# Dispatch softmax of a mixture stage: one exponential behind a subtracted maximum, and normalised rows moved to Pool

## The edit

The maximum of each group is subtracted by VectorE, which writes the difference to D1, and one in-place exponential follows over all 512 columns. VectorE sums the groups of D1 before its reciprocal. The rows xn of chunks 1 to 3 are computed by Pool, each directly before its gain, and no longer by ScalarE. Waits are adapted to this.

```diff
         def gain(pl, a):
+            if a:
+                pl.wait_ge(s["f_nb"], a + 1)
+                if a == 1:
+                    pl.wait_ge(ts["pe_t"], 2 * (STEPS + 4))
             for t in range(TPC):
-                pl.wait_ge(s["f_xn"], TPC * a + t + 1)
+                n = TPC * a + t
+                if a:
+                    pl.tensor_scalar(xn[:, a % 2, t, :], X[:, n, :], lnx[:, 1, n:n + 1], lnx[:, 2, n:n + 1], ALU.mult, ALU.add
+                                     ).then_inc(s["f_xn"], 1)
+                pl.wait_ge(s["f_xn"], n + 1)
...
         def disp(ac, a):
             ac.wait_ge(s["f_mxt"], a + 1)
-            if a:
-                ac.wait_ge(s["f_dtr"], a)
-            for g in range(8):
-                ac.activation(D1[:, g * GT:(g + 1) * GT], MM[0][:, g * GT:(g + 1) * GT], ACT.Exp,
-                              bias=sm1[:, a % 2, NMXD, g:g + 1], accum_out=sm1[:, a % 2, ZD, g:g + 1]).then_inc(s["f_d"], 1)
+            ac.activation(D1[:], D1[:], ACT.Exp).then_inc(s["f_d"], 1)
...
         def max_disp(dv, a):
             p = a % 2
             dv.wait_ge(s["f_lt"], a + 1)
-            if a >= 2:
-                dv.wait_ge(s["f_d"], 8 * (a - 1))
-            link(dv.tensor_reduce(sm1[:, p, MXD, :], MM[0][:].rearrange("p (g t) -> p g t", g=8), AX.X, ALU.max))
-            dv.tensor_scalar(sm1[:, p, NMXD, :], sm1[:, p, MXD, :], -1.0, None, ALU.mult).then_inc(s["f_mxt"], 1)
+            m0 = MM[0][:].rearrange("p (g t) -> p g t", g=8)
+            link(dv.tensor_reduce(sm1[:, p, MXD, :], m0, AX.X, ALU.max))
+            if a:
+                dv.wait_ge(s["f_dtr"], a)
+            dv.tensor_tensor(D1[:].rearrange("p (g t) -> p g t", g=8), m0, sm1[:, p, MXD, :].unsqueeze(2).broadcast_to([P, 8, GT]),
+                             ALU.subtract).then_inc(s["f_mxt"], 1)
...
         def by_slot(pe, a):
             pe.wait_ge(s["f_hlo"], 2 * (a + 1))
             if a:
-                pe.wait_ge(s["f_d"], 8 * a)
+                pe.wait_ge(s["f_mxt"], a)
...
             @block.scalar
             def _(ac):
-                rows(ac, 1)
                 disp(ac, 0)
                 comb(ac, 0)
...
                     ac.copy(E1T[:, a * CH:(a + 1) * CH], MM[2][:]).then_inc(s["f_e1t"], 1)
-                    if a + 2 < NC:
-                        rows(ac, a + 2)
...
                     link(dv.reciprocal(rz1[:, TPC * a:TPC * (a + 1)], sm1[:, p, Z, 0:TPC]))
-                    dv.wait_ge(s["f_d"], 8 * (a + 1))
+                    dv.wait_ge(s["f_d"], a + 1)
                     if a >= 2:
                         dv.wait_ge(s["sq_ok"], 8 * (a - 1))
+                    link(dv.tensor_reduce(sm1[:, p, ZD, :], D1[:].rearrange("p (g t) -> p g t", g=8), AX.X, ALU.add))
                     dv.reciprocal(sm1[:, p, RZ, :], sm1[:, p, ZD, :]).then_inc(s["f_z"], 1)
```

More of the change, by code:

```diff
@@ L1186, in rows @@
             ac.wait_ge(s["f_nb"], a + 1)
-            if a >= 2:
-                ac.wait_ge(s["f_xg"], TPC * (a - 1))
-            else:
-                ac.wait_ge(ts["pe_t"], 2 * (STEPS + 3 + a))
+            ac.wait_ge(ts["pe_t"], 2 * (STEPS + 3 + a))
             for t in range(TPC):
@@ L1608, in _ @@
                 for a in range(NC):
-                    pe.wait_ge(s["f_d"], 8 * (a + 1))
+                    pe.wait_ge(s["f_d"], a + 1)
                     if a:
```

## The computation

```python
xn = _l2norm(x) * scale * gamma_in          # x: layer-normed tokens, groups of 64
phi = _l2norm(slots1) * scale               # 8*16 = 128 slots
logits1 = jnp.einsum('bGgd,esd->bGges', xg, phi)
disp1 = jax.nn.softmax(logits1, axis=2)     # per slot, over the 64 tokens of a group
comb1 = jax.nn.softmax(logits1.reshape(b, G, g, E1 * S1), -1)   # per token, over the slots
slots = jnp.einsum('bGgd,bGges->bGesd', xg, disp1)
yn = _l2norm(slots) * scale * gamma2[None, None, :, None, :]
```

## Baseline

| what | us |
|---|---|
| median of 3 runs | 743.71 (742.99 to 743.89) |
| the profiled execution: its time / its span | 742.32 / 740.6 |
| TensorE matmul busy | 633.0 (85%) |
| VectorE busy | 456.4 (62%) |
| ScalarE busy | 373.8 (50%) |
| Pool busy | 291.6 (39%) |

### Its profile

How to read it: one execution, slowest core, us unless ns; L and a number is a source line. 1 busy time by engine, 2 the same in 40 slices (tenths; PEclk the granted TensorE clock), 3 DMA queues, 4 the chain that set the end, 5 groups by cost and what they waited for, 6 DMA issues and landing times.

```text
span 740.6 us, 11310 instructions
## 1 busy us (share of the span) xinstructions
PE 633.0 (85%) x3966; PEld 536.9 (73%) x3966; DVE 456.4 (62%) x1061; ACT 373.8 (50%) x944; POOL 291.6 (39%) x294
## 2 busy tenths in 40 slices
PE   1469998999899989798777777787998999999995
PEld 1358776878687868688666676556776799999992
DVE  5697897798879798557664664444666233233333
ACT  1775656566657666236655787353565232222220
POOL 6886576556745665534644221121000011111110
PEclk9977998999999989689997999996999799999998
DMA  6600000000000000000000200244100399999952
GB/s 121 165 0 1 1 28 32 12 2 27 32 12 7 1 0 1 1 0 1 1 1 0 65 1 1 64 129 181 53 2 1 115 278 326 307 330 300 326 172 97
DMA packets 24024, 59.20 MB, mean 80 GB/s; under 512 B 5664, under 2 KB 12960, under 8 KB 23968
## 3 DMA queue, kind: packets, MB, share of 16 engines
q1 hardware_dynamic: 19616, 53.70, 22.4%
q0 software_dynamic: 4352, 4.77, 3.3%
HBM read 53.70 MB, written 1.57 MB: 75 GB/s over the span
## 4 chain that ended last, share of the span: by engine, by line
PE 54%; DVE 14%; ACT 12%; POOL 10%; issue 8%; DMA 2%; SPq 0%; ACTq 0%; POOLq 0%; DVEq 0%
PE mm L175 12%; PE mm L1735 8%; PE op L1753 6%; DVE uc L789 5%; PE mm L1741 5%; PE op L175 4%; PE op L1721 2%; PE mm L929 2%; PE op L1723 2%; DVE sl2T L1570 1%; ACT uc L518 1%; ACT xn L385 1%; ACT u L514 1%; POOL rs L255 1%; PE mm L1703 1%
## 5 line engine op out<-in xcount | busy, mean ns | idle before, releaser
L1364 POOL DMA_DIRECT2D oall<-osb x32 | 22.2, 693 | 192.9 <-DVE osb L1583 191.0
L789 DVE SCALAR_TENSOR_TENSOR uc<-u,pc,uc 128x512 f32<-128x512 f32 (+1 forms) x96 | 82.5, 873 | 19.1 <-ACT uc L518 16.8
L1591 DVE SCALAR_TENSOR_TENSOR ac<-mm,b1b,gl 128x128 f32<-128x128 f32 x128 | 36.1, 344 | 91.3 <-ACT gl L1461 91.3
L1461 ACT ACTIVATE gl<-mm,b1b 128x128 f32<-128x128 f32 x128 | 36.5, 368 | 97.7 <-PE mm L1741 97.7
L175 PE MATMUL mm<-uchi,whi_z 128*128 128x512 f32 (+1 forms) x160 | 72.2, 451 | 13.6 <-ACT y L549 9.3
L175 PE MATMUL mm<-uchi,wlo_z 128*128 128x512 f32 (+1 forms) x160 | 69.0, 431 | 0.0
L385 ACT ACTIVATE xn<-X,nb,rs 128x192 f32<-128x192 f32 x80 | 37.3, 538 | 59.2 <-POOL nb L258 59.1
L1735 PE MATMUL mm<-sl2T,w1b 128*128 128x128 f32 x512 | 63.9, 279 | 1.5 <-DVE sl2T L1570 1.5
L1735 PEld LDWEIGHTS mm<-sl2T,w1b 128*128 128x128 f32 x512 | 62.6, 196 | 2.0 <-DVE sl2T L1570 1.9
L296 POOL TENSOR_TENSOR sglo<-sig,sghi 128x512 fp32r<-128x512 f32 x16 | 21.0, 1311 | 76.3 <-ACT sghi L533 76.2
L1753 PE MATMUL op<-w2b,ac 128*128 128x192 f32 x256 | 50.2, 339 | 0.4 <-DVE ac L1591 0.4
(11 more groups left out here) (273 smaller groups left out, 1679.8 us busy)
## 6 DMA issues: line engine op xcount, KB each, us to landing
w1b<-w SPq DMA_DIRECT2D x32, 768.0 KB, 8.5
w2b<-w SPq DMA_DIRECT2D x32, 384.0 KB, 4.9
wsl<-wsl SPq DMA_DIRECT2D x8, 576.0 KB, 4.3
b2b<-b SPq DMA_DIRECT2D x32, 96.0 KB, 6.7
oall<-osb POOLq DMA_DIRECT2D x32, 96.0 KB, 7.3
wst_z<-wz SPq DMA_DIRECT2D x4, 576.0 KB, 4.8
wst_u<-wu SPq DMA_DIRECT2D x4, 384.0 KB, 3.6
out<-X SPq DMA_DIRECT2D x8, 192.0 KB, 1.9
```

The costliest lines, as they stand in the source:

```text
L789: dv.scalar_tensor_tensor(out=o, in0=u[r, p, h, :, k:k + S], scalar=pc[r, l, h, W1 + k - 1:W1 + k], in1=o, op0=ALU.mult, op1=ALU.add).then ...
L1461: ac.activation(gl[:, n % 2, c, :], MM[2 * (n % 2) + 1][:, c * P:(c + 1) * P], ACT.Gelu_apprx_tanh, bias=b1b[:, k, HID // P + c:HID // P + ...
L1591: dv.scalar_tensor_tensor(out=ac2[:, n % 2, c, :], in0=MM[2 * (n % 2)][:, c * P:(c + 1) * P], scalar=b1b[:, k, c:c + 1], in1=gl[:, n % 2, ...
```

## A guess before measuring

The prediction took the four-chunk loop to be bound by latency, one chain mostly through VectorE, not ScalarE. Sum 3.0 plus subtraction 1.5 less rows 1.0 made 3.5 us more: 747.2 us, range 744.8 to 749.2.

## Timing with the edit

The edit cost 0.77% of the run time.

The changed kernel took 749.74 us (749.27 to 751.82 in five runs) against 743.89 us of the kernel before, a ratio of 1.0077 with a 95% interval of 1.0051 to 1.0103: 5.85 us slower. One of the five executions of the kernel before took 907.88 us; the ratio is without it. The profiled execution of the changed kernel took 751.82 us, with a span of 750.1 us; over the span TensorE's matmuls were busy 639.8 us, VectorE 462.3, ScalarE 361.9 and Pool 299.0 us, and the mean granted clock was 0.923.

The account below looks back on a forecast made before the run.

Parts of the forecast that it names:

- Eight exponentials off ScalarE give nothing.: First-level loop over four chunks: eight short exponentials per chunk leave ScalarE, but none stands in the chain; they give nothing.
- The sum stands in the chain in all four passes, 0.75 us each.: VectorE's sum over D1, between the reciprocals and the copies to DT: about 0.75 us per pass, 3.0 us added.
- The subtraction costs 0.5 us in three passes, against 1.0 us gained where the rows go.: VectorE's subtraction replaces a 0.17 us negation, adding 1.5 us over three passes; the pass losing rows gains 1.0, not 1.76.
- Pool's own rows should be hidden: Rows on Pool: its four gains took 2.24 us; twice that still ends before TensorE turns the chunk.
- the sum 3.0 + 1.5 - 1.0 = 3.5 us: Whole loop: sum over D1 3.0 us plus subtraction 1.5, less 1.0 gained where the rows go: 3.5 us more.

## Looking back

### Why the prediction was wrong

The direction and the mechanism of the direct cost were right: the kernel became slower since VectorE, not ScalarE, is the link of the chain in this loop. The size was not: 3.5 us were forecast, 5.85 us came, and 749.74 us lies above the range's end of 749.2 us.

**The main cause.** The change puts VectorE's sum over D1 and its subtraction, 0.69 us each, into a chain that runs through VectorE in every pass. With extra matmuls in TensorE's waits, which held the granted clock at 1.00 in all passes, the loop over the four chunks took 65.16 us before and 67.97 us after the change: 2.81 us are this added work. Without the extra matmuls the two profiled loops took 66.20 and 72.42 us, and TensorE's granted clock in the four passes was 1.00, 1.00, 1.00 and 0.91 before, 0.90, 0.90, 0.90 and 0.84 after. So of the 6.22 us between these two executions 3.41 us are clock. That pair lies further apart than the executions do on the average; what the change costs in clock there is smaller and known only roughly (below).

**"Eight exponentials off ScalarE give nothing."** Right. In the third pass, where no rows were moved, the kernel became 1.25 us longer at full clock, as much as the sum (0.73 us) and the subtraction (0.53 us) cost alone, so the lighter ScalarE gave nothing there. Its busy time in the loop, rows included, fell by 8.3 us. One exponential over 512 columns took 0.63 us where eight small ones came 0.29 us apart.

**"The sum stands in the chain in all four passes, 0.75 us each."** Right, nearly: the sum alone, added to the kernel before with its result unused, made a pass at full clock 0.73 us longer. Moved in three passes to a place where VectorE idles, it cost nothing there: VectorE still waited 0.91 us behind it, and the changed kernel came to 747.15 us, a ratio of 1.0018 (0.9991 to 1.0044) to the kernel before.

**"The subtraction costs 0.5 us in three passes, against 1.0 us gained where the rows go."** Nearly right: at full clock the four passes changed by 0.85, -0.01, 1.25 and 0.72 us, where the forecast comes to 1.25, 0.25, 1.25 and 0.75. The first pass came out 0.4 us better: there a small VectorE instruction ahead of the second half of YN took 0.56 us in the kernel before and 0.15 us in the changed one, so that this half began 1.50 us behind the first, not 1.91. That came with the rows: with the rows alone on Pool it took 0.15 us too, with the sum or the subtraction alone 0.57 and 0.56 us. The forecast of 3.5 us thus stands against 2.81 us of direct cost.

**"Pool's own rows should be hidden."** Right. They took 0.51 us each, with their gain 1.17 us per tile, and ended 2.3 us before TensorE wanted the chunk in the second pass. The rows alone on Pool gave 742.13 us, a ratio of 0.9988 (0.9957 to 1.0018), and the pass that had them on ScalarE became 1.23 us shorter.

**The step that failed** is the sum 3.0 + 1.5 - 1.0 = 3.5 us itself: it took every instruction but the moved ones at its duration of the kernel before. It had no term for TensorE, whose matmuls stand in the same chain. In the profiled executions that missing term measured 3.41 us, 1.65 us of it in the first pass: there the slots and the next logits took 5.74 us from the end of VectorE's copy in place of 4.08. In the second pass the eight matmuls behind YN took 2.45 us, at a granted clock of 0.50, in place of 1.33 at 1.00; since the chain of the kernel before did not run through them, 0.57 us of that came into the pass. A granted clock of 0.50 is the lower of the two levels, 1.2 GHz in place of 2.4. The Trainium skill describes such a fall in "TensorE: Matmul & The Clock Gate", section "HAM oscillation — how this bites in real kernels": a TensorE that waits for DMA between bursts of matmuls is throttled and starts the next burst cold. The lower level, 2.45 against 1.33 us, agrees; the waits here were for VectorE and short, 1.17 and 1.14 us before this fall, and that they brought it is not shown.

**What stays open.** How much of the 5.85 us is clock, on the average over executions, is known only roughly. On one chip the changed kernel lost 4.9 us, and with the clock held in both kernels 3.8 us, each uncertain by some 2.5 us; that leaves about 1.1 us for the clock, and the forecast of 3.5 us lies inside the uncertainty of the 4.9. The mean granted clock over the span points to as little: on that chip it was 0.926 in 29 executions of the kernel before and 0.924 in 12 of the changed one, a fall of 0.002, uncertain by 0.003. The lengths and clocks of the eight profiled passes alone would make it fall by 0.009 (an estimate). Holding the clock raised the mean by 0.004 in both kernels, and gained 3.8 us in the changed one and 2.6 us in the kernel before, whose own trace promised 1.0 us. So the kernel before must lose clock in passes where its profiled execution did not. The run that moved only the rows shows such a pass: TensorE waited 2.51 us ahead of the slots of the first chunk, as in the kernel before, yet the last eight matmuls of the slots took 2.76 us in place of 1.46 and the pass ran at 0.90 in place of 1.00. With the sum in the first pass that wait was 3.2 us, and the pass ran at 0.90 in all four traces without extra matmuls. The added work thus goes with more passes at a lower clock, but it is not their only cause, and which pass falls isn't fixed: the second one of the changed kernel had 0.90 in one trace and 1.00 in another.

### What to carry to other kernels

Work that is taken from a busy engine and given to the one that the chain runs through is paid in full wherever that engine stands in the chain, however short its busy share looks (VectorE's was 62%), and costs nothing where it waits anyway; put such work into that engine's idle time, or leave it. In a loop bound by latency, a longer wait of TensorE can have a second price: ask for the granted clock of each pass before and after, in more than one execution, and leave room in the range for it. And compare stretches of the loop, not spans: here stages that were not touched moved the span by several us from trace to trace.

### What the runs showed of the hardware that was not expected

The granted clock of the same pass of the same kernel differed between executions, 0.90 and 1.00 in the second pass of the changed kernel. In the trace with one more VectorE instruction of 0.69 us per pass, whose result nobody reads, the first two passes had 0.90 in place of 1.00; in the trace with the rows alone moved, the first pass had 0.90 too. The length of a single wait does not tell when it falls: in the second pass the kernel before waited 1.76 us ahead of the matmuls behind YN and ran them in 1.33 us, the changed kernel waited 1.17 us ahead of the slots and 1.14 us ahead of these matmuls and ran them in 2.45. 103 extra matmuls in the waits of the four passes, 22 of which took 2.87 us, went with a changed loop that was 4.5 us shorter, at 1.00 throughout.

A VectorE instruction on 4 columns, which took 0.15 to 0.24 us in the other passes, took 0.56 us in the first pass of the kernel before, beside four gains that Pool ran without a gap, and 0.15 us in the changed one, where rows and gains alternate on Pool. It goes with the rows: 0.15 us with the rows alone on Pool, 0.57 and 0.56 us with the sum or the subtraction alone, whose gains still ran without a gap. What in the gains delays it is not shown.
